# L3 attention: the output product and the output row of a tile become the first steps of the next slot, and scores and value product stand ahead of the norms' steps

## The chip, the cores and the metric

The kernel runs on one core of a Trainium2 chip. The metric is the device time of one launch in microseconds, and smaller is better. The kernel before takes 4050.16 us, the median of three runs (4048.13 to 4050.52). One further execution was profiled: it took 4056.86 us, and its span from the first to the last instruction is 4055.1 us. All rows below come from that execution.

## The reference, cut to what matters

Eight blocks follow each other over 2048 tokens of width 512 (input 4 x 512 x 512, from the last attention seen as 2 x 1024 x 512). Each is `x = x + layernorm(f(layernorm(x)))`. The change is in block seven, the attention of layer 3 (L3), which is in outline

```
h   = layernorm(x)                                  # 2 sequences of 1024 tokens
qkv = h @ Wqkv + bqkv;  q, k, v of width 128
p   = softmax(q @ k.T / sqrt(128))                  # 1024 keys for each query
y   = (p @ v) @ Wo + bo                             # width 512
x   = x + layernorm(y)
```

The block ahead of it is a two-layer product with one-bit weights (L2's FFN), and the block behind it a gated FFN with 4-bit packed weights (L3's FFN). Both meet the attention in one schedule.

## The kernel before, in words

The tokens lie in 16 tiles of 128. `x` stays in SBUF. Products in near-32-bit precision are made of three f16 matmuls (`three`, L257 to L259): high by high, high by low, low by high. So each operand has a high plane, which ScalarE writes as an f16 copy, and a low plane, which VectorE writes as a difference.

The last part of L2's attention, L2's FFN and L3's attention are one list of steps, `STEPS5`, which `late_steps()` (from L2533) writes out slot by slot, t = 0 to 51. The five engines each walk the same list and do their own part of every step: `pe_late` (from L2942), `act_late`, `dve_late`, `pool_late`. Engines meet only through semaphores, and an engine does its instructions strictly in the order of the list. So the place of a step in the list sets, for each engine, what it is queued behind. Nothing is planned by costs; the order is written by hand.

Attention fills the slots t = 32 to 47; slot t attends to tile a = t - 32. The steps of tile a are:

- `scores` (PE, six matmuls 128x512 into two banks of PSUM, `pair(a)`); it waits for the output row of tile a - 2 (`y_ready`), as that row is read from the same banks.
- `maximum` (DVE, L2918, then the small L2921), `exp` (ACT, L2789), `turn` (PE, eight transposes into banks 6 and 7, L3027).
- `p_hi` (ACT, L2796) and `p_lo` (DVE, L2924), the planes of the turned weights; `value` (PE, 24 matmuls 128x128).
- `o_hi` (ACT, L2802) and `o_lo` (DVE, L2928, L2930, L2932), the planes of the value product; `out` (PE, three matmuls 128x512).
- `y_out` (DVE, L2939), which scales the output, adds the bias and leaves the row y of the tile in SBUF.

Beside them stand the norms' steps, for the tiles that came out of attention earlier. In slot t, u = t - 1 is the row y that the slot before left:

- `stats` (DVE, L2823, L2831, L2838; then the power on POOL, L2690), `y_scale` (DVE, L2859), `y_norm` (ACT, L183), `add` (POOL, L2719: x = x + normed y), `late_stats` (DVE, L2849, L2854, L2855, with the low plane L2807 of an earlier tile in between; then the power on POOL, L2672).
- For the tile before that, z = t - 2: `x_scale` (DVE, L2863), `x_norm` (ACT, L218), `x_turn` (PE, L2950), `hi` (ACT, L2741), `lo` (DVE, L2807).

From slot 34 on each slot also unpacks weights of L3's FFN, four parts to a slot at three places: `w_open` (DVE L3113, then ACT L2781), `w_part` (POOL L2703, or L2710 and L2713, and L3131 as a part's low plane), `w_high` (ACT L3126). Some slots (31 to 33 and 35 to 37) project q, k or v for a later group of tiles: `project` on PE, then `plain` on ACT (L2763), `v_turn` on PE, and in the slot after `k_hi` and `k_lo`.

In the kernel before, a slot of attention has this order: `p_hi`, `stats`, `x_scale`, `x_norm`, weights, `scores` of tile a + 1, `x_turn`, `p_lo`, `value`, `y_scale`, `y_norm`, `hi`, `add`, weights, `maximum` and `exp` of a + 1, `o_hi`, `o_lo`, `out`, `late_stats`, `turn` of a + 1, `y_out`, weights, `project`, `plain`, `v_turn`.

Of the kernel before, what the change touches and what calls it, by code (L numbers as in the profile page):

```python
# [17 lines left out]
NT = TOK // P  # L18
# [16 lines left out]
class Tally:  # L35
# [5 lines left out]
    def add(self, n=1):  # L41
        self.off += n
# [40 lines left out]
def build(nc, A, start=0, stop=8):  # L83
# [4 lines left out]
    with ctx:  # L88
# [2444 lines left out]
        def late_steps():  # L2533

            first = 2 * NT
            y_slot = {(u if u < first else u + 1): u for u in range(3 * NT)}
            x_stats = {u + 2: u for u in range(first)}
            x_late = {u + 1: u for u in range(first, 3 * NT)}
            x_scale = {u + 2: u for u in range(3 * NT)}
            planes = {u + 3: u for u in range(first)}  # L2540
            hidden = {(7, 11, 18, 22)[g] + f: (g, f) for g in range(NG) for f in range(KT)}
            project = {(24, 28, 31, 35)[g] + f: (g, f) for g in range(NG) for f in range(3)}
            prep = {3: "parts", 4: "planes", 5: "planes", 6: "planes", 9: "w3", 12: "w6", 15: "z7"}
            early = [(i, n) for i in range(EARLY7) for n in range(KT if i < GU7 else 3)]
            steps = []
            add = lambda *s: steps.append(s)

            def weights(n):
                for _ in range(n):
                    if early and t >= first + 2:  # L2550
                        i, n = early.pop(0)
                        if i == 0 and n == 0:
                            add("w_open", 0)
                        if i >= GU7 and n == 2:
                            add("w_high", i)
                        add("w_part", i, n)
                        if n == 0 and i + 1 < EARLY7:
                            add("w_open", i + 1)

            for t in range(3 * NT + 4):  # L2560
                a = t - first
                attend, ahead = 0 <= a < NT, 0 <= a + 1 < NT
                u, v, z = y_slot.get(t, -1), x_stats.get(t, -1), x_scale.get(t, -1)
                late, w = x_late.get(t, -1), planes.get(t, -1)
                apart = z >= first
                if attend:
                    add("p_hi", a)
                if w >= 0:
                    add("hi", w)
                if t - 1 in project:  # L2570
                    add("k_hi", *project[t - 1])
                if u >= 0 or v >= 0:
                    add("stats", u, v)
                if w >= 0:
                    add("lo", w)
                if t - 1 in project:
                    add("k_lo", *project[t - 1])
                if apart:
                    add("x_scale", z)
                    add("x_norm", z)  # L2580
                weights(2)
                if ahead:
                    add("scores", a + 1)
                if apart:
                    add("x_turn", z)
                if t in prep:
                    add(prep[t], t - 3)
                if NT <= t + 1 < first:
                    add("scaled", t + 1 - NT)
                    add("biased", t + 1 - NT)  # L2590
                if NT <= t + 2 < first:
                    add("y", t + 2 - NT)
                if attend:
                    add("p_lo", a)
                    add("value", a)
                if t in hidden:
                    add("hidden", *hidden[t])
                if t in project and not ahead:
                    add("project", *project[t])
                if u >= 0:  # L2600
                    add("y_scale", u)
                    add("y_norm", u)
                if z >= 0 and not apart:
                    add("x_scale", z)
                    add("x_norm", z)
                if apart:
                    add("hi", z)
                if u >= 0:
                    add("add", u)
                weights(1)  # L2610
                if t in hidden:
                    add("h_hi", *hidden[t])
                    add("h_lo", *hidden[t])
                if ahead:
                    add("maximum", a + 1)
                    add("exp", a + 1)
                if attend:
                    add("o_hi", a)
                    add("o_lo", a)
                    add("out", a)  # L2620
                if late >= 0:
                    add("late_stats", late, z if apart else -1)
                elif apart:
                    add("lo", z)
                if ahead:
                    add("turn", a + 1)
                if attend:
                    add("y_out", a)
                weights(1)
                if z >= 0 and not apart:  # L2630
                    add("x_turn", z)
                if t in project:
                    if ahead:
                        add("project", *project[t])
                    add("plain", *project[t])
                    add("v_turn", *project[t])
            return steps

        STEPS5 = late_steps()
        Y5, X5 = NT * (4 - start - yb), NT * (5 - start)  # L2640

# [851 lines left out]
```

## Time and profile before

| | |
|---|---|
| median of 3 runs | 4050.16 us |
| profiled execution, and its span | 4056.86 us, 4055.1 us |
| PE busy | 3593.6 us, 89% |
| DVE busy | 2888.5 us, 71% |
| ACT busy | 2359.5 us, 58% |
| POOL busy | 2079.4 us, 51% |
| granted TensorE clock, mean | 0.954 of full speed |
| first and last output row of the attention (L2939) | 3600.57 us, 3759.14 us |

The busy shares are averages over eight blocks with different limits. The slots with the steps that the change moves lie between about 3584 and 3770 us of the span. In a row of the timeline the first number is the start in us from the start of the span, the second the duration in us; in brackets stands how long the engine had sat idle and what ended that.

### The profile page before, as it was taken

To read this page: it belongs to the slowest core of one execution; us is meant where nothing else is said; L and a number is where in the kernel's file an instruction comes from. 1 tells how busy PE (TensorE), PEld (TensorE's weight loads), DVE (VectorE), ACT (ScalarE), POOL (GpSimd) and SP (SyncE) were. 2 spreads that over 40 slices of the span, in tenths; PEclk is the share of its full clock that TensorE was granted. 3 is DMA by queue.
4 is the path that set the end of the run, shared out by engine and by line. 5 is a ranking of instruction groups with operands and counts; after the bars stand their busy time and mean duration, and the time that the engine had idled before them with its cause. 6 is when DMAs were issued, how large, how long until landed. Compare 5 with 4: busy or idle time off the path is not lost.

```text
span 4055.1 us, 62815 instructions
## 1 busy us (share of the span) xinstructions
PE 3593.6 (89%) x21250; PEld 1806.9 (45%) x21250; DVE 2888.5 (71%) x4612; ACT 2359.5 (58%) x4071; POOL 2079.4 (51%) x1710
## 2 busy tenths in 40 slices
PE   3899998989998779999998999999999995776799
PEld 1344443323322345555554555555555553343344
DVE  4544336766774468888888888888888885657787
ACT  4533323555566466667676666666676663455665
POOL 4700000000001257787787877778787775546754
PEclk9999997989889899999999999999999997989999
DMA  3200001010100100000000000000000001012000
GB/s 104 68 8 1 1 20 29 2 17 7 31 11 1 41 13 2 24 13 26 14 14 25 1 26 14 20 19 1 26 13 26 6 1 65 1 54 75 13 11 32
DMA packets 58879, 88.92 MB, mean 22 GB/s; under 512 B 11429, under 2 KB 32440, under 8 KB 58548
## 3 DMA queue, kind: packets, MB, share of 16 engines
q1 hardware_dynamic: 57880, 84.15, 7.2%
q8 instruction: 183, 3.00, 0.3%
q14 instruction: 144, 1.18, 0.1%
q10 hardware_dynamic: 672, 0.59, 0.1%
HBM read 71.05 MB, written 6.85 MB: 19 GB/s over the span
## 4 chain that ended last, share of the span: by engine, by line
PE 61%; DVE 12%; issue 8%; ACT 6%; POOL 4%; SPq 1%; DVEq 0%; DMA 0%; ACTq 0%; POOLq 0%
PE psum L257 13%; PE psum L258 12%; PE psum L259 12%; PE psum L1402 3%; PE psum L2512 2%; PE psum L2500 2%; PE psum L2508 2%; DVE arena L1568 2%; PE psum L1375 2%; PE psum L2469 2%; PE psum L1386 2%; PE psum L3165 1%; PE psum L3166 1%; PE psum L2491 1%; DVE x L2194 1%
## 5 line engine op out<-in xcount | busy, mean ns | idle before, releaser
L257 PE MATMUL psum<-xt_hi,arena 128*128 128x512 f16 (+1 forms) x1920 | 743.7, 387 | 22.0 <-ACT arena L2022 5.9
L258 PE MATMUL psum<-xt_lo,arena 128*128 128x512 f16 (+1 forms) x1920 | 742.2, 387 | 0.0
L259 PE MATMUL psum<-xt_hi,arena 128*128 128x512 f16 (+1 forms) x1920 | 740.1, 385 | 0.0
L2295 POOL TENSOR_TENSOR arena<-arena 128x1024 f16<-128x1024 f16 x256 | 514.1, 2027 | 48.3 <-DVE arena L2106 32.2
L257 PE MATMUL psum<-arena 128*128 128x512 f16 (+1 forms) x1152 | 418.7, 367 | 60.2 <-DVE arena L2930 25.7
L1568 DVE TENSOR_REDUCE arena<-psum 128x1 f32<-128x512 f32 (+3 forms) x608 | 370.9, 656 | 127.4 <-PE psum L1375 125.8
L1517 ACT ACTIVATE arena<-psum 128x512 f32<-128x512 f32 x576 | 317.7, 598 | 214.6 <-PE psum L1386 153.1
L259 PE MATMUL psum<-arena 128*128 128x512 f16 (+1 forms) x1152 | 418.4, 367 | 0.0
L258 PE MATMUL psum<-arena 128*128 128x512 f16 (+1 forms) x1152 | 418.4, 367 | 0.0
L1316 POOL TENSOR_TENSOR rs<-sd,epsc 128x1 f32<-128x1 f32 x15 | 8.1, 539 | 779.1 <-DVE sd L1616 779.1
L2300 POOL TENSOR_TENSOR arena<-arena 128x512 f16<-128x512 f16 x256 | 315.0, 1249 | 4.3 <-PE psum L2480 4.1
L259 PEld LDWEIGHTS psum<-xt_hi,arena 128*128 128x128 f16 (+1 forms) x1920 | 190.8, 99 | 236.4 <-issue 17.0
L257 PEld LDWEIGHTS psum<-xt_hi,arena 128*128 128x128 f16 (+1 forms) x1920 | 191.0, 99 | 227.1 <-issue 17.7
L2194 DVE SCALAR_TENSOR_TENSOR x<-arena,x 128x512 f32<-128x512 f32 x288 | 280.6, 974 | 8.1 <-ACT x L2015 1.3
L2194 DVE SCALAR_TENSOR_TENSOR arena<-arena 128x512 f32<-128x512 f32 x288 | 276.3, 960 | 6.8
L2322 POOL TENSOR_TENSOR arena<-arena 128x256 f32<-128x256 f32 x128 | 144.9, 1132 | 261.0 <-ACT arena L2067 261.0
L258 PEld LDWEIGHTS psum<-xt_lo,arena 128*128 128x128 f16 (+1 forms) x1920 | 190.9, 99 | 193.8 <-issue 14.7
L2014 ACT ACTIVATE arena<-psum 128x512 f32<-128x512 f32 x192 | 115.1, 600 | 173.4 <-PE psum L259 158.2
L1375 PE MATMUL psum<-arena 50*128 50x512 f16 (+3 forms) x768 | 197.2, 358 | 15.1 <-DVE arena L1568 12.9
L257 PEld LDWEIGHTS psum<-arena 128*128 128x128 f16 x1152 | 124.4, 108 | 188.4 <-DVE arena L2930 28.8
L1386 PE MATMUL psum<-arena 51*128 51x512 f16 x576 | 189.6, 411 | 14.7 <-DMA arena<-arena 9.0
L2045 ACT ACTIVATE arena<-psum 128x512 f32<-128x512 f32 x128 | 76.5, 598 | 201.4 <-PE psum L2480 201.4
(364 smaller groups left out, 8322.8 us busy)
## 6 DMA issues: line engine op xcount, KB each, us to landing
arena<-m_wi SPq DMA_DIRECT2D x64, 320.0 KB, 2.9
arena<-m_wo SPq DMA_DIRECT2D x32, 256.0 KB, 2.7
arena<-arena SPq DMA_DIRECT2D x90, 64.0 KB
x<-L_attn_x SPq DMA_DIRECT2D x4, 1024.0 KB, 5.2
arena<-gate_wT SPq DMA_DIRECT2D x16, 224.0 KB, 2.5
arena<-up_wT SPq DMA_DIRECT2D x16, 224.0 KB, 2.4
arena<-down_wT SPq DMA_DIRECT2D x14, 256.0 KB, 2.6
out<-x SPq DMA_DIRECT2D x3, 1024.0 KB, 4.6
```

The lines of the kernel that those rows point to most:

```text
L257: nc.tensor.matmul(out, lh, rh, start=start, stop=False)
L258: nc.tensor.matmul(out, lh, rl, start=False, stop=False)
L259: return nc.tensor.matmul(out, ll, rh, start=False, stop=stop)
L1375: last = nc.tensor.matmul(out[:, a * w:(a + 1) * w], a2_qs[rows, h0 % (H2 // 2) + a, t * P:(t + 1) * P], a2_ks[b][rows, c:c + w], start=no ...
L1386: last = nc.tensor.matmul(out, a2_ks[b][rows, k * P:(k + 1) * P], a2_qs[rows, h4 // 2 * 4:h4 // 2 * 4 + 4, t * P:(t + 1) * P], start=True, ...
L1402: last = nc.tensor.matmul(psum[j * VW:(j + 1) * VW, 6, :], a2_v[b][:, g % (t + 1), :], a2_ps[(group2[p] + g) % 3][:, j, :], start=False, s ...
L1517: nc.scalar.activation(a2_ps[group % 3][:, u[0] % 4, :], psum[:, 3 + e % 3, :], ACT.Exp).then_inc(a2_e, 1)
L1568: nc.vector.tensor_reduce(a2_mx[:, q % 2, c // 512, h0:h0 + heads], bank[:, 0:heads * w].rearrange("p (h c) -> p h c", h=heads), AXX, ALU. ...
L2194: v = nc.vector.scalar_tensor_tensor(out=out, in0=m4_hb[:, i, j:j + GW], scalar=m4_cp[:, i * KC + j:i * KC + j + 1], in1=out, op0=ALU.mult ...
L2295: nc.gpsimd.tensor_tensor(m4_ar[:, q], heads[q].broadcast_to([P, HG, P]), m4_le.unsqueeze(1).broadcast_to([P, HG, P]), ALU.mult).then_inc( ...
L2300: nc.gpsimd.tensor_tensor(m4_ab[:, q].rearrange("p (h c) -> p h c", c=PS), heads[q].broadcast_to([P, HG, PS]), m4_on[:, 0:PS].unsqueeze(1) ...
L2322: nc.gpsimd.tensor_tensor(m4_sq[:, 0:2, :], m4_sq[:, 0:2, :], m4_sq[:, 2:4, :], ALU.add).then_inc(m4_qs, 1)
```

## The change

Within each slot of attention the steps are put into another order. `out` and `y_out` of tile a leave slot a and become the first steps of slot a + 1, around its `p_hi`. Then follow `scores` of a + 1, `p_lo`, `value`, `maximum`, `exp` and `o_hi`, all ahead of `stats` and the other steps of the norms. `o_lo` and `turn` stay late in the slot. In slot 31, which attends to no tile, `maximum` and `exp` of tile 0 come right behind its `scores`. No instruction is added, dropped or altered.

```diff
                 apart = z >= first
+                if 0 <= a - 1 < NT:
+                    add("out", a - 1)
                 if attend:
                     add("p_hi", a)
+                if 0 <= a - 1 < NT:
+                    add("y_out", a - 1)
+                if attend:
+                    if ahead:
+                        add("scores", a + 1)
+                    add("p_lo", a)
+                    add("value", a)
+                    if ahead:
+                        add("maximum", a + 1)
+                        add("exp", a + 1)
+                    add("o_hi", a)
                 if w >= 0:
                     add("hi", w)
...
                 weights(2)
-                if ahead:
+                if ahead and not attend:
                     add("scores", a + 1)
+                    add("maximum", a + 1)
+                    add("exp", a + 1)
...
-                if attend:
-                    add("p_lo", a)
-                    add("value", a)
...
-                if ahead:
-                    add("maximum", a + 1)
-                    add("exp", a + 1)
                 if attend:
-                    add("o_hi", a)
                     add("o_lo", a)
-                    add("out", a)
                 if late >= 0:
                     add("late_stats", late, z if apart else -1)
                 elif apart:
                     add("lo", z)
                 if ahead:
                     add("turn", a + 1)
-                if attend:
-                    add("y_out", a)
                 weights(1)
```

## Rows read from the trace of the kernel before

**Rows 1.** Stretches of the attention: PE, PEld, DVE, ACT, POOL busy (instructions), PEclk, DMA share, GB/s

```profile
3676.00:3702.00 26.00, 16.33 (x140) 10.61 (x139) 20.69 (x53) 15.60 (x24) 16.53 (x21) 1.00 0.25 67
3730.00:3760.00 30.00, 15.79 (x126) 10.84 (x123) 21.39 (x54) 16.87 (x28) 21.67 (x24) 0.89 0.26 72
```

**Rows 2.** Timeline of DVE, slot 40 (start, duration, line, operation, idle before)

```profile
3685.10 0.75 DVE L2939 SCALAR_TENSOR_TENSOR arena<-psum,arena 128x512 f32<-128x512 f32 x1
3686.00 0.69 DVE L2823 BATCH_NORM_STATS2 st<-arena 128x6 f32<-128x512 f32 x1
...
3687.24 0.68 DVE L3113 TENSOR_SCALAR arena<-arena,sh 128x896 int32<-128x896 int32 x1
3687.84 1.22 DVE L2924 TENSOR_TENSOR arena<-psum,arena 128x1024 f16<-128x1024 f32 x1
3688.97 0.20 DVE L2859 TENSOR_SCALAR rs<-mv,rs 128x1 f32<-128x1 f32 x1
3689.09 1.21 DVE L2918 TENSOR_REDUCE arena<-psum 128x1 f32<-128x1024 f32 x1
...
3691.93 0.29 DVE L2930 TENSOR_TENSOR arena<-psum,arena 128x128 f16<-128x128 f32 x1 [1.37 <-ACT arena L2802]
...
3692.20 0.68 DVE L2849 BATCH_NORM_STATS2 st<-x 128x6 f32<-128x512 f32 x1
...
3693.71 0.75 DVE L2939 SCALAR_TENSOR_TENSOR arena<-psum,arena 128x512 f32<-128x512 f32 x1
```

**Rows 3.** Timeline of ACT, the same slot

```profile
3687.42 0.81 ACT L218 ACTIVATE xn<-x,rs 128x512 f32<-128x512 f32 x1 [1.00 <-DVE rs L2863]
3688.14 0.93 ACT L2781 ACTIVATE arena<-arena 128x896 f16<-128x896 int32 x1
3689.27 0.81 ACT L183 ACTIVATE tmp<-arena,rs 128x512 f32<-128x512 f32 x1 [0.19 <-DVE rs L2859]
...
3690.53 1.11 ACT L2789 ACTIVATE arena<-psum,arena 128x1024 f32<-128x1024 f32 x1
```

**Rows 4.** Timeline of POOL, the same slot

```profile
3687.35 0.98 POOL L2690 TENSOR_TENSOR rs<-sd,epsc 128x1 f32<-128x1 f32 x1 [0.64 <-DVE sd L2838]
...
3690.16 1.26 POOL L2719 TENSOR_TENSOR x<-x,tmp 128x512 f32<-128x512 f32 x1 [0.69 <-ACT tmp L183]
```

**Rows 5.** Timeline of PE, the first and the last of six matmuls of scores

```profile
3685.91 0.39 PE L257 MATMUL psum<-arena 128*128 128x512 f16 x1 [0.55 <-DVE arena L2939]
...
3687.00 0.38 PE L259 MATMUL psum<-arena 128*128 128x512 f16 x1
```

**Rows 6.** Timeline of DVE, last output row and slot 48, which has norms but no attention

```profile
3759.14 0.75 DVE L2939 SCALAR_TENSOR_TENSOR arena<-psum,arena 128x512 f32<-128x512 f32 x1
...
3762.20 0.21 DVE L2859 TENSOR_SCALAR rs<-mv,rs 128x1 f32<-128x1 f32 x1 [0.44 <-POOL rs L2690]
3765.89 0.69 DVE L2849 BATCH_NORM_STATS2 st<-x 128x6 f32<-128x512 f32 x1 [3.47 <-POOL x L2719]
```

**Rows 7.** Timeline of DVE, the output rows of tiles 2, 6 and 9

```profile
3632.31 0.75 DVE L2939 SCALAR_TENSOR_TENSOR arena<-psum,arena 128x512 f32<-128x512 f32 x1
...
3676.48 0.75 DVE L2939 SCALAR_TENSOR_TENSOR arena<-psum,arena 128x512 f32<-128x512 f32 x1
...
3702.12 0.75 DVE L2939 SCALAR_TENSOR_TENSOR arena<-psum,arena 128x512 f32<-128x512 f32 x1
```

**Rows 8.** Timeline of slot 36: the first matmul of a projection, and the copy behind it

```profile
3652.70 0.38 PE L257 MATMUL psum<-xt_hi,arena 128*128 128x512 f16 x1
...
3655.49 0.69 ACT L2763 ACTIVATE arena<-psum,arena 128x512 f32<-128x512 f32 x1 [4.71 <-PE psum L259]
```

**Rows 9.** Timeline of ACT, the first two casts of packed weights, slot 34

```profile
3625.20 2.86 ACT L2781 ACTIVATE arena<-arena 128x1536 f16<-128x1536 int32 x2 [1.09 <-DVE arena L3113]
```

**Rows 10.** Timeline of PE, the first and the last of six matmuls of the first scores

```profile
3580.47 0.59 PE L257 MATMUL psum<-arena 128*128 128x512 f16 x1 [2.59 <-DVE arena L2909]
...
3582.56 0.63 PE L259 MATMUL psum<-arena 128*128 128x512 f16 x1
```

## The prediction, written before the changed kernel ran

> **What bounds the kernel now.** The table of the page gives PE 89% of the span, but the change lies in a stretch where PE is not full, so I went to the busy time by stretch first. From 3676 to 3702 us PE is busy 16.3 of 26 us and DVE 20.7; from 3730 to 3760 it is 15.8 and 21.4 of 30 [rows 1]. Next I read the timeline of DVE through one slot of attention, number 40, from one output row to the next: 8.61 us (3685.10 to 3693.71) [rows 2]. DVE works nearly all of it. Its one longer pause is 1.37 us ahead of o_lo, for ScalarE's o_hi. That o_hi is queued behind exp, and exp waits for the maximum, which DVE itself made 1.44 us before exp began [rows 2, 3]. So the slot's time is DVE's queue plus one trip over ACT.
>
> The trip that matters for the change is another one, and in this slot it is hidden. From y_scale (DVE, 3688.97) the new row goes to y_norm (ACT, 3689.27), to the add (POOL, 3690.16, 1.26 us long) and back to late_stats (DVE, 3692.20) [rows 2 to 4]. Between its two ends DVE has the maximum, the pause for o_hi and o_lo to do, 3.2 us in all. The trip itself needs 0.30 until y_norm starts, 0.89 until the add starts (POOL stood idle ahead of it, so nothing of that is queue), 1.26 for the add, and a few hundredths for the signal: 2.5 us. It fits into 3.2.
>
> **What the same steps cost without cover.** Slot 48 has the norms but no attention. There DVE stands 0.44 us ahead of y_scale for the power on POOL, and 3.47 us ahead of late_stats for the add [rows 6]. From the output row to late_stats it takes 6.75 us with only some 2.8 us of DVE's work in it. This is the best witness for the new order, since the change takes exactly the long attention steps out from between these ends.
>
> **The change, part by part.** No instruction is added; only places in five queues change. SP issues no DMA out of these steps, so its queue is untouched, except that its first packed weights wait for the y_norm of slot 31, which now stands behind exp of tile 0; that is a few us on data used some 40 us later, and I cost it at nothing.
>
> I lay slot 40 out anew, in us from the start of the output row on DVE.
>
> - Output row at 0. Scores begin 0.81 later (3685.10 to 3685.91) and need 1.09 + 0.38 = 1.47 [rows 2, 5]: done at 2.3. Meanwhile DVE does p_lo, 1.13 from start to next start, free at 1.8. It waits 0.5 for the scores. New wait, 0.5.
> - Maximum at 2.3, with its small scaling 1.3: DVE free at 3.6. Exp at 2.3 + 1.44 = 3.75, o_hi done 1.37 to 1.40 behind exp's start, at 5.1 [rows 2, 3]. o_hi is now done before DVE needs it: the pause of 1.37 goes.
> - The row's statistics begin at 3.6 instead of 0.9. The power starts 1.35 behind (3686.00 to 3687.35) at 5.0 and lasts 0.98 [rows 2, 4]: 6.0. DVE has only w_open between, free at 5.5. The wait for the power, covered by p_lo before, is bare: 0.5. y_scale at 6.0.
> - ACT: x_norm at 5.15, behind o_hi; the cast 0.72 later at 5.9; it takes 0.94, so y_norm starts at 6.8 rather than at 6.3 [rows 3]. Add 0.89 later at 7.7, done 9.0 [rows 3, 4]. DVE in that time has o_lo and its two small ones, 0.5 us, and then stands from 6.5 to 9.0. New wait, 2.5.
> - late_stats at 9.0; from there to the next output row 1.51, as before [rows 2]. Sum 10.5 against 8.6: plus 1.9.
>
> PE follows: value 2.1 to 3.7, x_turn at 6.0, turn until 7.6, out until 8.3, so the product of the output waits for nobody and p_hi is done by 8.7. PE has 2 us to spare and may not bound the slot. The cross-check from slot 48: its 6.75, plus 2.7 for p_lo, the wait and the maximum ahead of the statistics, plus 1.5 behind, is 11.0 [rows 2, 6], for a slot with wider work on POOL than slot 40's.
>
> Now the groups of slots, before against after:
>
> - Slots 39 to 41 (output rows 7 to 9) take 25.64 us together [rows 7]. By the walk above, with pieces from 896 to 512 wide, 10.6 + 10.5 + 10.1 = 31.2. Plus 5.6.
> - Slots 42 to 47 take 57.02 (3702.12 to 3759.14) [rows 6, 7]. They have the down weights, whose POOL parts stand ahead of the add; the walk gives 11.4 for each of five, as slot 48's 11.0 with one unpacking more. The last has no scores and maximum, 9.7. Sum 66.7, plus 9.7.
> - Slots 35 to 38 take 44.17 (3632.31 to 3676.48) [rows 7]. Their casts are 1.43 long (2.86 for two) instead of 0.93 [rows 9]: 11.0 for the plain slot 35. Slots 36 to 38 also have k_hi on ACT and k_lo on POOL or DVE behind the attention's steps, 0.5 to 1.1 more. The projection needs 2.8 us until its copy starts (3652.70 to 3655.49) [rows 8]; out is now queued behind turn and projection and ends at 11, just beside DVE; in slot 37 it also stands behind v_turn, which waits for the copy, and costs 1 more. I take 11.0 + 12.0 + 13.0 + 11.5 = 47.5. On the other side the projection no longer stands between output row and p_hi, so these slots were already 11.3 and lose least. Plus 3.3.
> - Slots 31 to 34: PE bound by the projections. p_lo no longer stands behind two openings of weights in slot 34, which brings some 2 to 5 us, but the two casts of 2.86 us [rows 9], the parts on POOL and the add come later by as much. Plus 1, between minus 3 and plus 3.
>
> Sum at full clock: 5.6 + 9.7 + 3.3 + 1 = plus 19.6 us. Behind the last output row slots 48 to 51 keep their order: nothing.
>
> **PE's clock.** The granted clock was 1.00 from 3676 to 3702, where PE was busy 63% of the time, and 0.89 from 3730 to 3760, where it was 53% [rows 1]. The new slots hold the same work in a longer time, about 50%, and have one pause of 3 us from the end of out to the next scores. Scores at the low level (1.2 GHz) take 2.09 + 0.63 = 2.72 instead of 1.47 [rows 5, 10]; they are on DVE's path now, so such a slot costs 1.25 more. From no slot (0) to all of twelve (15). I take a third of them, nearer to the 0.89 row: plus 4.
>
> Total plus 23.6. The profiled execution took 4056.9, which would give 4080.5; it lay 6.7 above the median of the runs, so against the median 4050.2 the forecast is 4073.8, rounded 4074.
>
> **The rivals.**
>
> A. The other side: the trip over y_norm and add stays hidden. Then each of 13 slots would lose its pause of 1.37 and more ahead of o_lo, 18 to 20 us, and pay only 0.5 for scores: minus 12 us, 4038. It decides at the point where DVE has 2.5 us of work between y_scale and late_stats. For it: DVE's work of a slot is only some 7 us. Against it: the list leaves o_lo alone there, and slot 48 shows the bare wait, 3.47 [rows 6]. 10%.
>
> B. The clock stays low in every slot: all twelve pay 1.25, plus 15 instead of 4, in all plus 34.6, 4085. For it: the long pause is right ahead of scores, and the first scores, behind a pause of 2.59 us, ran low throughout [rows 10]. Against it: turns and out in one run of 2 us, and the 0.89 row. 12%. The Trainium skill, "TensorE: Matmul & The Clock Gate", section "Part 1: The HAM clock gate", says that the array's default is the throttled 1.2 GHz and that only recent activity releases it; by it alone the thinned slots would drift to this case. The rows agree in direction, as more pause goes with the lower mean.
>
> C. No change within measurement: the projection slots and slot 34 gain some 15 us, since p_hi and p_lo are no longer behind copies and openings, and pay back the rest: 4050. Slots 35 to 38 are long for that reason, but they are four. 6%.
>
> **How the numbers follow.** The forecast, the norms' trip laid bare with a part of the clock's price, has 72%, with its own range from 4060 (walks 1 us too long in each slot) to 4083. The range for 8 in 10 reaches past it on both sides, 4053 to 4085. A measurement of this kernel tells 0.2%, 8 us, from no change. Faster by more: A, and a little of C, 11%. Within: C and the lower edge, 7%. Slower: 82%.
>
> **What would show it.** In the changed profile late_stats (L2849) should stand idle 2 to 3 us for POOL's add (L2719) in nearly every slot, y_scale (L2859) about 0.5 for the power (L2690), and the pause of o_lo for o_hi should be gone. The output rows should be 10 to 11.5 us apart. The granted clock from slot 39 on should be under 0.95. Wrong would be: output rows under 9 us apart, or a late_stats that waits for nothing (A); a clock near 0.6 with scores at 2.7 us throughout (B); or an output row that waits for PE's out in plain slots, by which PE would be the bound that I excluded.

## The result, and the profile after

The changed kernel takes 4087.96 us (median of 4 runs, 4085.02 to 4090.95) against 4049.14 for the kernel before: ratio 1.0104, 95% interval 1.0087 to 1.0120 (the quotient of the two medians is 1.0096). It is slower, as forecast, but by more: 37.8 us over the 4050.2 that the forecast started from, where 23.8 was forecast, and above the upper end of the range, 4085. The profiled execution took 4090.95 us with a span of 4089.1, that is 34.0 us more than the span before.

Most of it lies between the first and the last output row of the attention. Before, these rows start at 3600.57 and 3759.14 [rows 6 has the last], 158.6 us apart. After, they are (timeline of DVE, the changed kernel; L2944 is the output row):

```profile
3602.72 0.75 DVE L2944 SCALAR_TENSOR_TENSOR arena<-psum,arena 128x512 f32<-128x512 f32 x1 [6.33 <-PE psum L259]
...
3633.54 0.75 DVE L2944 SCALAR_TENSOR_TENSOR arena<-psum,arena 128x512 f32<-128x512 f32 x1
...
3685.58 0.75 DVE L2944 SCALAR_TENSOR_TENSOR arena<-psum,arena 128x512 f32<-128x512 f32 x1
...
3718.59 0.75 DVE L2944 SCALAR_TENSOR_TENSOR arena<-psum,arena 128x512 f32<-128x512 f32 x1
...
3793.18 0.75 DVE L2944 SCALAR_TENSOR_TENSOR arena<-psum,arena 128x512 f32<-128x512 f32 x1
```

From the first to the last it takes 190.5 us, 31.9 more, and from the last row to the end 295.9 us, as before (4055.1 - 3759.14 = 296.0). The start of the first row is not a fair zero, though. Up to the statistics of slot 31 both kernels have the same steps, and the profile of the changed kernel gets there 2.7 us earlier (first row the kernel before, second the changed one):

```profile
3577.22 0.69 DVE L2823 BATCH_NORM_STATS2 st<-arena 128x6 f32<-128x512 f32 x1 [2.11 <-POOL arena L2722]
```

```profile
3574.53 0.69 DVE L2828 BATCH_NORM_STATS2 st<-arena 128x6 f32<-128x512 f32 x1 [2.11 <-POOL arena L2727]
```

From there to the last output row it is 181.92 us before and 218.65 after. So the change costs 36.7 us in this stage, and the 34.0 of the spans hide 2.7 of it. By the groups of the forecast, against [rows 6, 7]:

| output rows | before | after | difference | forecast, at full clock |
|---|---|---|---|---|
| up to 2 (start of the row) | 3632.31 | 3633.54 | +1.2 | +1 |
| 2 to 6 (slots 35 to 38) | 44.2 | 52.0 | +7.9 | +3.3 |
| 6 to 9 (slots 39 to 41) | 25.6 | 33.0 | +7.4 | +5.6 |
| 9 to 15 (slots 42 to 47) | 57.0 | 74.6 | +17.6 | +9.7 |
| sum | | | +34.1 | +19.6, and +4 for the clock |

Counted from the statistics of slot 31, the first line is 55.1 us before and 59.0 after, +3.9 and not +1.2.

The slot that the forecast laid out anew, number 40 [rows 2 to 4], looks like this on DVE in the changed kernel (its waits and most of its long instructions):

```profile
3697.52 0.75 DVE L2944 SCALAR_TENSOR_TENSOR arena<-psum,arena 128x512 f32<-128x512 f32 x1
3698.19 1.21 DVE L2929 TENSOR_TENSOR arena<-psum,arena 128x1024 f16<-128x1024 f32 x1
3699.84 1.22 DVE L2923 TENSOR_REDUCE arena<-psum 128x1 f32<-128x1024 f32 x1 [0.43 <-PE psum L259]
...
3701.22 0.69 DVE L2828 BATCH_NORM_STATS2 st<-arena 128x6 f32<-128x512 f32 x1
...
3702.46 0.68 DVE L3118 TENSOR_SCALAR arena<-arena,sh 128x896 int32<-128x896 int32 x1
3703.58 0.21 DVE L2864 TENSOR_SCALAR rs<-mv,rs 128x1 f32<-128x1 f32 x1 [0.44 <-POOL rs L2695]
...
3703.78 0.27 DVE L2935 TENSOR_TENSOR arena<-psum,arena 128x128 f16<-128x128 f32 x1
...
3706.49 0.69 DVE L2854 BATCH_NORM_STATS2 st<-x 128x6 f32<-128x512 f32 x1 [2.37 <-POOL x L2724]
...
3708.01 0.75 DVE L2944 SCALAR_TENSOR_TENSOR arena<-psum,arena 128x512 f32<-128x512 f32 x1
```

The slot is 10.49 us long; 10.5 was forecast. The pause ahead of o_lo (L2935) is gone. Three waits stand in its place: 0.43 for the scores (0.5 forecast), 0.44 for the power (0.5), and 2.37 ahead of late_stats for POOL's add (2.5). Beside it the trip itself, on ACT and POOL:

```profile
3704.20 0.80 ACT L183 ACTIVATE tmp<-arena,rs 128x512 f32<-128x512 f32 x1
```

```profile
3705.08 1.26 POOL L2724 TENSOR_TENSOR x<-x,tmp 128x512 f32<-128x512 f32 x1 [0.39 <-ACT tmp L183]
```

Over the slots 35 to 47 the waits of the changed kernel are, in the view of who waited for whom (total us, times, longest), among others:

```profile
DVE st L2854 <- POOL x L2724: 40.5, 13, 4.5
...
DVE arena L2923 <- PE psum L259: 11.0, 12, 1.7
...
DVE rs L2864 <- POOL rs L2695: 5.6, 12, 0.6
```

and in the kernel before, over the same slots, in this order of things:

```profile
DVE arena L2930 <- ACT arena L2802: 23.9, 13, 3.2
```

So 23.9 us of waiting for o_hi were traded for 57.1 us of other waits on the same engine, and the difference, 33.2, is about the loss of those slots, 32.9. With all its other waits taken in, DVE's idle time between these rows grew from 35.4 to 66.9 us.

That leaves the question why the sum came out at 34, or 36.7 in the stage itself, and not at 24. PE's clock is the first suspect. By stretches, after (the columns are those of [rows 1]):

```profile
3676.00:3702.00 26.00, 15.43 (x101) 10.42 (x98) 16.23 (x38) 12.31 (x18) 12.91 (x14) 0.74 0.21 52
3730.00:3760.00 30.00, 18.23 (x100) 11.37 (x101) 17.25 (x41) 12.90 (x21) 15.66 (x16) 0.73 0.21 64
```

Where [rows 1] has 1.00 and 0.89 there is 0.74 and 0.73 now. The sharpest witness is slot 44, in which all six matmuls of scores ran at the low level, behind a pause of 4.15 us:

```profile
3744.32 0.61 PE L257 MATMUL psum<-arena 128*128 128x512 f16 x1 [4.15 <-DVE arena L2944]
...
3746.43 0.63 PE L259 MATMUL psum<-arena 128*128 128x512 f16 x1
```

In that slot the maximum waits 1.71 us instead of 0.43, and so it does in two more. Experiments had to show how much of the loss is clock.

### The profile page after: what moved, and what is told of

The parts are those of the page before. It is cut to its first block, busy times and chain, and to the rows that moved or that the text cites. A ratio compares the mean times of both kernels' runs of the same rounds, so it can differ in the third digit from the quotient of the medians.

```text
span 4089.1 us, 62815 instructions
## 1 busy us (share of the span) xinstructions
PE 3607.9 (88%) x21250; PEld 1816.7 (44%) x21250; DVE 2887.7 (71%) x4612; ACT 2359.7 (58%) x4071; POOL 2079.0 (51%) x1710
## 4 chain that ended last, share of the span: by engine, by line
PE 61%; DVE 13%; issue 8%; ACT 5%; POOL 5%; SPq 1%; DVEq 0%; DMA 0%; ACTq 0%; POOLq 0%
PE psum L257 13%; PE psum L258 12%; PE psum L259 12%; PE psum L1402 3%; PE psum L2512 2%; DVE arena L1568 2%; PE psum L2500 2%; PE psum L2508 2%; PE psum L2469 2%; PE psum L1375 2%; PE psum L1386 1%; PE psum L3170 1%; PE psum L3171 1%; PE psum L2491 1%; DVE x L2194 1%
## 5 line engine op out<-in xcount | busy, mean ns | idle before, releaser
L257 PE MATMUL psum<-arena 128*128 128x512 f16 (+1 forms) x1152 | 424.2, 371 | 60.4 <-DVE arena L2944 33.8
L258 PE MATMUL psum<-arena 128*128 128x512 f16 (+1 forms) x1152 | 424.1, 371 | 0.0
L259 PE MATMUL psum<-arena 128*128 128x512 f16 (+1 forms) x1152 | 423.5, 371 | 0.0
```

Source lines behind the costliest of these rows:

```text
L257: nc.tensor.matmul(out, lh, rh, start=start, stop=False)
L258: nc.tensor.matmul(out, lh, rl, start=False, stop=False)
L259: return nc.tensor.matmul(out, ll, rh, start=False, stop=stop)
```

## The experiments

In every profile I read the same stretches, from the rows y_out (us). The profiles reach the statistics of slot 31 up to 15 us apart (3560.8 in e4, 3576.2 in e5), though the code ahead of it is the same (see the last section), so these stretches say more than the totals. "Whole" is the stretch from the statistics of slot 31 to row 15; it takes in what a change does ahead of row 0. "Add" is the sum of the waits of late_stats for POOL's add in the attention and behind it.

| kernel | median, us | whole | rows 0 to 15 | rows 2 to 6 | rows 6 to 15 | add |
|---|---|---|---|---|---|---|
| before | 4049 to 4050 | 181.9 | 158.6 | 44.2 | 82.7 | 3.8 |
| changed | 4087.96 | 218.7 | 190.5 | 52.0 | 107.6 | 49.6 |
| e2, front half of the change only | 4086.44 | 217.8 | 195.0 | 51.4 | 108.0 | 49.6 |
| e3, out and y_out only | 4050.64 | 181.9 | 155.1 | 45.4 | 82.5 | 4.3 |
| e4, changed, norms ahead of maximum | 4072.88 | 210.6 | 182.6 | 51.8 | 100.1 | 34.1 |
| e8, e4 with the add ahead of weights | 4066.07 | 197.9 | 169.9 | 53.3 | 87.9 | 3.5 |
| e1, changed, 16 fillers | 4081.16 | 213.3 | 185.3 | 52.1 | 102.4 | 49.6 |
| e5, changed, 26 fillers | 4085.40 | 213.1 | 184.9 | 52.0 | 102.1 | 49.3 |
| e9, e5 with fillers from slot 35 | 4077.13 | 209.4 | 181.5 | 48.6 | 102.1 | 49.3 |
| e6, before, 8 fillers | 4050.79 | 182.0 | 158.7 | 44.2 | 82.7 | 3.9 |
| e7, before, weights later | 4039.75 | 172.3 | 148.9 | 41.8 | 77.2 | 3.8 |
| e10, e7 with out, y_out of tiles 0, 1 moved | 4038.17 | 171.6 | 144.9 | 42.0 | 78.6 | 3.5 |

### Which half of the change costs

e2 leaves `out` and `y_out` where they were:

```diff
-                if 0 <= a - 1 < NT:
-                    add("out", a - 1)
                 if attend:
                     add("p_hi", a)
-                if 0 <= a - 1 < NT:
-                    add("y_out", a - 1)
...
                     add("o_lo", a)
+                    add("out", a)
...
                     add("turn", a + 1)
+                if attend:
+                    add("y_out", a)
```

> Only one half of the change: scores, p_lo, value, maximum, exp and o_hi ahead of the norms' steps, but out and y_out at their old places in slot a. Theory (the loss is the norms' trip laid bare by the maximum's move): nearly the whole loss stays, 4080 to 4092 against 4049, late_stats waits 2.3 to 4 us for the add in each slot. Rival (the loss comes from out and y_out, which stand behind turn, projections and the cast of weights): 4050 to 4060.

Measured: 4086.44 us, ratio 1.0094 (1.0077 to 1.0111), and the waits for the add are 49.6 us, to a tenth those of the full change. The slot of tile 8 in this kernel, all the waits of DVE:

```profile
3699.62 1.23 DVE L2922 TENSOR_REDUCE arena<-psum 128x1 f32<-128x1024 f32 x1 [1.70 <-PE psum L259]
3703.37 0.21 DVE L2863 TENSOR_SCALAR rs<-mv,rs 128x1 f32<-128x1 f32 x1 [0.44 <-POOL rs L2694]
3706.28 0.69 DVE L2853 BATCH_NORM_STATS2 st<-x 128x6 f32<-128x512 f32 x1 [2.38 <-POOL x L2723]
```

They are the three waits of the changed kernel, with scores at the low clock. The front half alone has nearly the whole loss, 35.9 of 36.7 us in the stage.

e3 is the other half alone: the kernel before, with `out` and `y_out` of tile a - 1 around `p_hi` of slot a.

> Only the other half: out and y_out as the first steps of the next slot, all else as before. Theory: out now ends behind turn, so the output row comes about 0.5 us later in each slot, and behind the projection in three slots, 2 us each: plus 8 to 14 us, and late_stats waits for the add nowhere. Rival (this half carries the loss): plus 25 to 40.

Measured: 4050.64 us, ratio 1.0002 (0.9991 to 1.0013). I had expected plus 8 to 14 us, and that missed. The half microsecond per slot that I charged for out behind turn is not there from slot 39 on: rows 6 to 15 take 82.5 us, 82.7 before. Rows 0 to 2 take 27.2 us where the kernel before needs 31.7, but row 0 comes 3.4 us later, as out of tile 0 now stands behind a projection. The net gain of some 1.2 us pays for the projection slots. So moving the output product costs nothing by itself: the stage takes 181.9 us in both.

### The norms' trip

e4 puts three steps of the norms back ahead of the maximum, in the changed kernel:

```diff
                     if ahead:
                         add("scores", a + 1)
+                    add("stats", u, v)
                     add("p_lo", a)
                     add("value", a)
+                    if u >= first:
+                        add("y_scale", u)
+                        add("y_norm", u)
                     if ahead:
                         add("maximum", a + 1)
...
```

> The changed kernel with stats, y_scale and y_norm moved ahead of maximum and exp, so that the maximum again covers part of the trip over y_norm and add. Theory: the pause of late_stats goes from 2.4 to 4.5 us down to under 1, a slot takes about 9.3 instead of 10.5 to 12.8, PE's row of x_turn, turn and out ends last; in all 4058 to 4070. Rival (the slot is bound elsewhere, by PE's order): no change from the changed kernel, 4083 to 4090.

Measured: 4072.88 us, ratio 1.0068 (1.0051 to 1.0085): 15 us better than the changed kernel, but the waits for the add fell only to 34.1 us. I had expected under 1 us each. In slots 39 to 41 there is none and in slot 42 it is 0.23, as meant; in slots 43, 44, 46 and 47, which have parts of the down weights ahead of the add, it is 3.4 to 4.6. The projection slots 36 and 37 keep 4.5 us each. For the down weights the reason stands in ACT's and POOL's timelines of this kernel (slot 44):

```profile
3728.21 1.11 ACT L2798 ACTIVATE arena<-psum,arena 128x1024 f32<-128x1024 f32 x1 [0.44 <-DVE arena L2930]
...
3730.18 0.62 ACT L3135 ACTIVATE arena<-arena 128x512 f16<-128x512 f32 x1
```

```profile
3730.88 1.16 POOL L3140 TENSOR_TENSOR arena<-arena 128x512 f16<-128x512 f32 x1 [4.58 <-ACT arena L3135]
3731.99 1.15 POOL L2719 TENSOR_TENSOR arena<-arena 128x512 f16<-128x512 f16 x1
3733.10 1.26 POOL L2728 TENSOR_TENSOR x<-x,tmp 128x512 f32<-128x512 f32 x1
```

The cast w_high (L3135) is behind exp (L2798) on ACT, a part of weights (L3140) waits 4.58 us for it on POOL, and the add (L2728) is behind that part. e8 moves the add ahead of it as well: the same kernel with `add("add", u)` right behind y_norm.

> The changed kernel with stats, y_scale and y_norm ahead of the maximum, as in the run before, and now also the add ahead of all unpacking of weights on POOL. In the run without the last step late_stats still waited 34.1 us in all for the add, which stood behind parts of weights that wait for casts behind exp. Theory: these waits fall under 8 us in all, total 4052 to 4064. Rival (PE's row of x_turn, turn and out ends last anyway): within 4 us of the 4072.9 of that run.

Measured: 4066.07 us, ratio 1.0045 (1.0030 to 1.0059). No slot of attention waits for the add any more; the 3.5 us that are left are slot 48's. The time is 2 us above what I gave, and 6.8 below e4's, more than the 4 us that the rival allowed. Rows 6 to 15 are down from 107.6 to 87.9 us, so in the slots without a projection 20 of the 25 us of loss are undone by three norm steps and one add in another place. A part of the 20 is clock: it is 0.89 over these rows in e8 and 0.77 in the changed kernel. What is left in slot 40 of e8, 9.1 us long, is a wait of low plane for x_turn's result:

```profile
3695.82 0.69 DVE L2817 TENSOR_TENSOR xt_lo<-psum,xt_hi 128x512 f16<-128x512 f32 x1 [1.09 <-ACT xt_hi L2751]
```

Rows 2 to 6 are still 53.3 us, though no wait for the add is left there. In these slots the output row waits for PE's out, which stands behind the projection: 2.06, 3.74 and, the longest, 5.17 us.

```profile
3666.24 0.75 DVE L2949 SCALAR_TENSOR_TENSOR arena<-psum,arena 128x512 f32<-128x512 f32 x1 [5.17 <-PE psum L259]
```

So once the trip is covered, PE's queue ends last there; no run takes that wait away by itself.

### The clock

e1 adds matmuls that compute nothing of use to PE's two pauses in slots 39 to 47 of the changed kernel, 8 behind value and 8 behind out. They read the projection's weights and write to PSUM bank 5, which nobody uses then:

```diff
...
                     add("value", a)
+                    if a >= 7:
+                        add("fill", a, 8)
...
+                elif what == "fill":
+                    for k in range(f[0]):
+                        nc.tensor.matmul(psum[:, 5, 0:384], a6_wh[:, k % 2, 0:P], a6_wh[:, 2, :], start=True, stop=True)
```

> The changed kernel with 16 more matmuls of 384 columns in each of slots 39 to 47, written to a PSUM bank that nobody reads then: 8 behind value, 8 behind out, where PE stands idle for 2.4 and 3 us. Theory (the slot is bound by the norms' trip, and the low clock adds up to 1.28 us to the scores that are now on DVE's path): granted clock from 3686 to 3793 us rises from 0.75 to over 0.95, every scores takes 1.5 us, output rows 6 to 15, which took 107.6 us in the changed kernel, come in 98 to 101, in all 7 to 10 us less. Rival (the clock is a symptom of the longer slots and costs nothing): the clock rises, the slots stay as long, within 1 us in all. Rival (PE is the bound in the new order): the slots get longer by the filler, 1.3 to 2.6 us each.

e5 has 12 and 14 of them:

> The changed kernel with still more filler matmuls on PE in slots 39 to 47, 12 behind value and 14 behind out (8 and 8 before, which left the granted clock at 0.95 and 0.86 from 3708 us on). Theory (the low clock sits on DVE's path in the new order): clock 1.00, output rows 9 to 14, 58.4 us apart in the run with 16 fillers and 63.2 in the changed kernel, come in 56 to 58, and the last slot falls from 11.4 to about 10. Rival (the rest over my walk is a queue on ACT and POOL and no clock): rows 9 to 14 stay at 58 and more, the last slot at 11.4, with the clock at 1.00. Rival (filler in the way): longer.

and e9 begins them in slot 35:

> The changed kernel with filler on PE as in the run with 26 matmuls a slot, and now also 12 behind value in slots 35 to 37 and 14 behind out in slot 35. From output row 2 to row 6 the changed kernel takes 52.0 us where the walk at full clock gave 47.5. Theory (a part of that is the low clock, in scores in slot 35 and in x_turn, turn and projection in slot 37): rows 2 to 6 fall to 48.5 to 50.5 with the clock over 0.95. Rival (all of it is queues: k_hi and k_lo behind exp, out behind the projection): 51.5 and more at a clock over 0.95. Rows 6 to 15 as in that run, 102.

Over rows 6 to 15 the clock is, in the changed kernel, in e1 and in e5 (one stretch each):

```profile
3685.00:3793.00 108.00, 60.80 (x391) 40.97 (x391) 63.08 (x155) 47.58 (x79) 58.05 (x63) 0.77 0.21 55
```

```profile
3675.00:3777.50 102.50, 71.25 (x533) 46.84 (x531) 62.72 (x155) 47.60 (x79) 58.13 (x63) 0.93 0.20 59
```

```profile
3687.20:3789.30 102.10, 81.77 (x622) 52.48 (x620) 62.44 (x155) 47.70 (x79) 58.09 (x63) 0.98 0.21 59
```

With 140 to 230 more matmuls the stretch takes 5.2 to 5.5 us less, 102.4 and 102.1 instead of 107.6. DVE, ACT and POOL are as busy as before; the waits for the add are the same to 0.3 us. So the rival that a low clock costs nothing falls, and so does the one by which PE is the bound. My figure was 7 to 10 us in e1; the clock there was still 0.93. In e5 the output rows 9 to 14 are 59.6 us apart, not 56 to 58 (they are 59.6 in e1 too, the 58.4 that the expectation names is my misreading of that run), while the last slot fell to 10.2 as expected. Slot 39, which is entered at the low clock from slot 38, kept 0.9 us of it, the maximum waiting 1.36 instead of 0.43. e9 takes 48.6 us for rows 2 to 6, 3.4 less, inside the 48.5 to 50.5 of the theory, at a clock of 0.95. Together the filler is worth 3.4 + 5.5 = 8.9 us; with what is left at the low level in slots 38, 39 and 45 to 46 I estimate the price of the clock at 9 to 11 us; 8.9 of it is measured. In totals: 4077.13 us for e9, ratio 1.0069 (1.0049 to 1.0090), against 1.0104 (1.0087 to 1.0120). These intervals just touch, so it is the stage that shows the gain. The median of e5, 4085.40, shows no such gain, and its rows say why: the difference is smaller than what these programs vary by ahead of the attention.

The control is e6, the kernel before with 8 fillers behind value from slot 39 on.

> The kernel before with 8 filler matmuls behind value in slots 39 to 47, where PE idles 1.7 to 2.5 us. Theory (the old order has scores and value beside DVE's own work, so the clock costs it nothing): granted clock from 3702 on rises from 0.91 to 0.98 or more, output rows 6 to 15 stay within 1 us of 82.7 us, total within 3 us of 4049. Rival (a low clock costs any order alike): rows 6 to 15 take 3 to 5 us less.

Measured: 4050.79 us, ratio 0.9996 (0.9986 to 1.0005), rows 6 to 15 82.7 us as before. The clock rose only from 0.91 to 0.94 from 3702 us on, less than the 0.98 that I gave, so this is a weaker control than planned. What it shows is that a part of the low clock goes away without a tenth of a microsecond of gain; in the old order scores and value lie beside DVE's own work. That the old order would lose nothing at the 0.77 of the new one is not shown.

### A better order

The walk through the old slot says that DVE pauses 1.37 us for o_hi [rows 2], and that one more thing could be done there. e7 takes the kernel before and moves the first two parts of weights behind exp and o_hi, and the add ahead of them. As maximum, exp and o_hi go up with the add, the third part stands behind them too:

```diff
-                weights(2)
+                if not attend:
+                    weights(2)
...
                 if u >= 0:
                     add("add", u)
+                if attend:
+                    if ahead:
+                        add("maximum", a + 1)
+                        add("exp", a + 1)
+                    add("o_hi", a)
+                    weights(2)
                 weights(1)
...
```

> The kernel before with the first two parts of weights of a slot moved from ahead of p_lo to behind exp and o_hi, and the add ahead of them. Theory (a slot is DVE's queue plus the trip over exp and o_hi; the opening of weights can fill that pause of 1.37 us, and the power on POOL and the trip over y_norm and add get shorter): output rows 8.1 to 8.4 us apart in slots 38 to 41, 8.5 to 9.2 from 42 on, total 4040 to 4046. Rival (POOL is the bound, as it must wait for y_norm before the add with nothing to do): 9 and more in each slot from 42 on, total 4049 or above.

Measured: 4039.75 us (10 runs), ratio 0.9973 (0.9959 to 0.9986): faster than both, and just under the 4040 to 4046 of the theory. Slots 39 to 42 take 8.0 us each (38, which I had counted in, 11.9; slot 45, with 9.8, is longer than the 9.2 I gave), rows 6 to 15 77.2 us instead of 82.7, and the stage 9.7 us less. One slot of it on DVE:

```profile
3672.17 0.75 DVE L2945 SCALAR_TENSOR_TENSOR arena<-psum,arena 128x512 f32<-128x512 f32 x1
...
3675.57 1.21 DVE L2924 TENSOR_REDUCE arena<-psum 128x1 f32<-128x1024 f32 x1
...
3676.89 1.50 DVE L3119 TENSOR_SCALAR arena<-arena,sh 128x896 int32<-128x896 int32 x1
...
3678.41 0.29 DVE L2936 TENSOR_TENSOR arena<-psum,arena 128x128 f16<-128x128 f32 x1
...
3680.19 0.75 DVE L2945 SCALAR_TENSOR_TENSOR arena<-psum,arena 128x512 f32<-128x512 f32 x1
```

The profile shows no idle time of DVE in it; 0.8 us of the opening is a wait of another kind, told in the last section. The clock over rows 6 to 15 is 1.00 in e7 and 0.94 before. In e6 a clock of 0.96 there gained the old order nothing. Which of the moved steps brings how much was not separated. e10 adds the one piece of the change that had brought something, for tiles 0 and 1 alone.

> The kernel before with the weights' parts behind exp and o_hi, which made it 0.27% faster, and in addition out and y_out of tiles 0 and 1 as first steps of the next slot. With that half of the change alone output rows 0 to 2 took 27.2 us instead of 31.7. Theory (in slots 33 and 34 p_hi and p_lo no longer wait behind the product and the openings of weights): rows 0 to 2, 29.9 us with the weights late, take 26.5 to 28.5, the rest of the stage unchanged at 119 us, total 2 to 3 us less, 4036 to 4042. Rival (the slots from 35 on wait for weights or projections that end where they ended): row 3 comes where it came, no gain.

Measured: 4038.17 us (12 runs), ratio 0.9975 (0.9963 to 0.9987). Rows 0 to 2 take 24.3 us, less than the 26.5 I hoped for, and rows 0 to 15 144.9 instead of 148.9. But as in e3 row 0 comes later, here by 3.4 us, so the whole stage takes 171.6 us instead of 172.3. Its last slot is 9.5 us instead of 8.3, and from the last row to the end it needs 297.9 instead of 297.4. A gain of e10 over e7 is not shown, neither by the totals nor by the stage.

## Why the prediction was wrong

The direction, the place and the main mechanism were right: the steps behind the last output row played no part, the plain slots are bound by DVE's queue with the trip over y_norm and the add laid bare, and slot 48's row [rows 6] was the right witness. The new slot 40 came out at 10.49 us for 10.5, and slot 41 at 10.2 once the clock is full for 10.1. That the rows up to 2 read +1.2 for +1 is luck: 2.7 us of earlier arrival hide a cost of 3.9. Rivals A and C are excluded; the wait of late_stats is there in all slots. The front half alone (e2) has the loss, and taking the bareness away (e8) gives most of it back where no projection runs.

The step that failed most is the last term of the sum, the price of PE's clock. I put it at 4 us: a third of twelve slots, "nearer to the 0.89 row". The granted clock went to 0.77, not near 0.89, and it is worth 9 to 11 us (e1, e5, e9). The error in the argument was to read the clock off the share of busy time, which over rows 6 to 15 fell only from 59% (48.9 of 82.5 us) to 56% (60.8 of 108), while in e7 it is 58% at a clock of 1.00:

```profile
3664.00:3741.00 77.00, 44.58 (x395) 29.86 (x393) 66.80 (x152) 49.65 (x79) 56.24 (x64) 1.00 0.28 78
```

The pauses of PE grew with the change: the longest in old slot 40 was 1.66 us, and the scores that ran low in slots 35 and 44 had 4.32 and 4.15 ahead of them. But the single pause does not tell the level either. The scores of slot 41 began at the full level behind 3.13 us and fell during their fifth matmul, and those of slot 39 ran low from their start behind 1.90:

```profile
3686.39 0.61 PE L257 MATMUL psum<-arena 128*128 128x512 f16 x1 [1.90 <-DVE arena L2944]
```

What makes the clock fall is not shown. A low clock also stretches the slot, hence the pause, and may so keep itself low; this argument isn't tested. Rival B, with 15 us for the clock, got 12%. Its total of 4085 was the nearest, but the measured 9 to 11 lie between its price and mine, and not every scores ran low. The Trainium skill, "TensorE: Matmul & The Clock Gate", section "Part 1: The HAM clock gate", treats the throttled rate as the default which activity has to lift. The runs agree as far as they go: 0.77 became 0.98 by filler alone.

The second term that was sized too small is that of slots 31 to 34, put at plus 1, between minus 3 and plus 3. It is plus 3.9, counted from the statistics of slot 31. The forecast priced out behind a projection in slots 36 to 38, but not ahead of them, where the out of tiles 0 and 1 stands behind one as well: the output rows 0 and 1 wait 6.33 and 4.93 us for PE, 1.57 and 0.46 before, and row 0 comes 4.8 us later. In e3, which moves out and y_out alone, row 0 comes 3.4 us later.

The third is the walk itself in the slots with queues behind the attention's steps, about 4.4 us. At nearly full clock rows 6 to 15 take 102.1 us where I had 31.2 + 66.7 = 97.9 (0.9 of it clock in slot 39), and rows 2 to 6 48.6 for 47.5. Three queues were left out:

- A cast at the end of a slot. The opening of weights stands behind late_stats in two slots of six, and its cast on ACT is ahead of p_hi. In slot 43 p_hi starts only at 3731.40, and p_lo waits 0.95 us. As out and y_out were moved into the next slot, that cast now sits between the old tile and the new one.

```profile
3730.86 0.63 ACT L2786 ACTIVATE arena<-arena 128x512 f16<-128x512 int32 x1 [2.69 <-DVE arena L3118]
3731.40 1.00 ACT L2801 ACTIVATE arena<-psum 128x1024 f16<-128x1024 f32 x1
```

```profile
3732.43 1.23 DVE L2929 TENSOR_TENSOR arena<-psum,arena 128x1024 f16<-128x1024 f32 x1 [0.95 <-ACT arena L2801]
```

- w_high behind exp and o_hi on ACT, and so the add behind a part of weights on POOL. In slot 47, which I had at 9.7, there is no exp, but o_hi waits for value, and late_stats waits 4.54 us for the add.
- k_lo of the v plane in slot 38 waits 0.74 us for a copy on ACT that is behind exp:

```profile
3678.61 0.69 DVE L2914 TENSOR_TENSOR arena<-psum,arena 128x512 f16<-128x512 f32 x1 [0.74 <-ACT arena L2778]
```

So of the 36.7 us of the stage 19.6 were in the walk at full clock. The 2.9 missed ahead of row 2, the 4.4 of the queues and a clock of some 10 instead of 4 make the rest. The last is what the other terms leave over and agrees with the 9 to 11 of the fillers. Between the 36.7 of the stage and the 37.8 of the medians lies no more than the runs of one kernel differ by.

Most of what the forecast named as signs held: the waits of late_stats, 2 to 4.5 us in every slot; about 0.5 for the power; no pause of o_lo but in slot 47 (0.79 us); a clock under 0.95. The output rows from 2 on are 10.5 to 14.4 us apart, wider than the 10 to 11.5 given. The output row did wait for PE's out behind the projections of slots 36 and 37 (0.42 and 2.23 us).

## What to carry to other kernels

When steps in an in-order queue are moved ahead of others, list for the ones left behind which trip over other engines they used to cover, and look for a place of the program where that trip already runs bare: its waits there are the price. Where the new order puts PE's work on the path of another engine, price it at both levels of the clock, and do not read the level off the share of busy time: 56%, 58% and 59% went with 0.77, 1.00 and 0.94 here. When two profiles are compared by stage, begin at the last step that both have in common, or a step that is moved ahead of the first row escapes the count. And fill a pause with the work that has no one waiting for it; here the order that puts the unpacking of weights there is 10 us faster, while hurrying the attention itself cost 38.

## What the runs showed of the hardware that I had not expected

The opening of a 896-wide piece on DVE takes 0.68 us in [rows 2] and 1.50 us in e7, where POOL's add is running when it starts (timeline of POOL, e7):

```profile
3676.64 1.27 POOL L2725 TENSOR_TENSOR x<-x,tmp 128x512 f32<-128x512 f32 x1 [1.67 <-ACT tmp L183]
```

The add ends at 3677.91 and the opening at 3678.39: 0.48 behind it, less than the 0.68 of a whole opening, as if most of its work had waited for the add. The other way round, the power on POOL takes 0.98 us beside a 896-wide opening [rows 4] and 0.55 where no opening runs (3680.37 in e7). The Trainium skill, "SBUF — State Buffer", section "SBUF: two separate sides", says that VectorE and GpSimd share a pair of ports under an exclusive lock held for a whole instruction, and that VectorE takes it in a 2-port mode, or with two inputs in SBUF against a GpSimd instruction that reads SBUF. These rows agree with such a lock; which mode the opening runs in they don't show. In e7 this costs nothing, as the opening lies in the pause.

The same code ahead of the attention has more than one length. L2's attention, from the first to the last L1871, takes 1726.8 us in the profiles of the kernel before and of the changed kernel, and 1717.6 us in those of e1 and e4, though nothing in it differs; e2, e8 and e9 lie between, at 1723.9, 1721.4 and 1719.3:

```profile
L1871 ACT ACTIVATE arena<-arena x32: 705/707/710, 1473.2 to 3200.0; 128x512 f16<-128x512 f32 x32
```

```profile
L1871 ACT ACTIVATE arena<-arena x32: 705/707/713, 1470.3 to 3187.9; 128x512 f16<-128x512 f32 x32
```

The first row is of the kernel before, the second of e1. Nine microseconds are as much as most effects studied here, which is why they were read from the stage and not from the totals. Where the nine come from was not looked into.
